# Expert outputs gated and added into x in DRAM tile by tile, in place of a combine stage; filling rows written from SBUF

## The diff under test

The combine stage is gone. Routing writes each row's token number and gate behind its 256 features (`z_rows` is now 258 wide), and stores x from SBUF into `x_sum` in DRAM. In the experts' loop VectorE multiplies y by the gate of its row and adds a bias that ScalarE has multiplied by the gate; GpSimd copies token numbers and gates out of the loaded rows and, for each tile, adds y into `x_sum` by two indirect DMAs that add in DRAM. Two rows of one token can stand in different tiles, so the stores of a tile wait until those of the tile before have landed. After the experts x is loaded back from `x_sum` by the same stage that opens the kernel. The filling rows come from a tile of zeros with a token number past the real ones, stored in three portions of two DMAs from ScalarE's queue during the first attention; before, three DMAs from x in DRAM went out on SyncE's queue.

```diff
-def first_stage(nc, x_sb, shift, rstd, x_in, x_load, ident_load, weights):
+def first_stage(nc, x_sb, shift, rstd, x_in, x_load, turn, plain, weights, tag, nowhere=None):
...
             @block.gpsimd
             def _(pool):
+                if nowhere is not None:
+                    nc.gpsimd.memset(nowhere[:, :, :], 0.0).then_inc(cleared, 1)
+                    pool.wait_ge(cleared, 1)
+                    nc.gpsimd.iota(nowhere[:, :, D], [[P, ST]], base=B * S, channel_multiplier=1,
+                                   allow_small_or_imprecise_dtypes=True).then_inc(cleared, 1)
+                    pool.wait_ge(cleared, 2)
                 weights.blank(nc.gpsimd)
...
-            for dst, src, done in background:
-                sp.dma_start(dst, src).then_inc(done, 16)
...
             def body(b, tasks, before, first, last):
+                if background and isinstance(b, int):
+                    for dst, src, done in background[0 if first else 2 if last else 1]:
+                        nc.scalar.dma_start(dst, src).then_inc(done, 16)
...
+ZW = D + 2
...
+                for b in range(B):
+                    sp.dma_start(x_sum[b * S:(b + 1) * S, :].rearrange("(t p) d -> p t d", p=P),
+                                 x_sb[:, b * TB:(b + 1) * TB, :]).then_inc(x_kept, 16)
+                sp.wait_ge(x_kept, 16 * B)
...
+                nc.gpsimd.iota(z[:, :, D], [[P, NT]], base=0, channel_multiplier=1,
+                               allow_small_or_imprecise_dtypes=True)
...
             for c in range(TOPK * NT):
+                if c == NT:
+                    pool.wait_ge(scattered, 16 * NT)
+                    nc.gpsimd.tensor_copy(first_gate, second_gate[:, :]).then_inc(regated, 1)
+                    pool.wait_ge(regated, 1)
                 nc.gpsimd.indirect_dma_start(z_rows, bass.IndirectOffsetOnAxis(ap=slot[:, c:c + 1], axis=0),
                                              z[:, c % NT, :], None).then_inc(scattered, 16)
...
-            def load_biases(i, r):
-                e = expert_of(i)
-
-                reached(sp, h_made, (i - 1) * HC + 1)
+            def load_b1(i, r):
+                e = expert_of(i)
+                reached(sp, h_made, (i - 1) * HC)
...
-            def load_tokens(i):
-                reached(sp, z_turned, i)
...
+            def load_tokens(i, r):
+                reached(sp, z_turned, i - 1)
+                reached(sp, kept, i - 1)
...
             def body(i, half, r, first, last):
                 ahead = not isinstance(i, int) or i + AHEAD < SLOT_TILES
+                if not last:
+                    load_b1(i + 1, 1 - r)
                 if ahead:
-                    load_tokens(i + AHEAD)
+                    load_tokens(i + AHEAD, r)
                     load_weights(i + AHEAD, r)
                 if not last:
-                    load_biases(i + 1, 1 - r)
-                if not first:
-                    store(i - 1, 1 - r)
+                    load_b2(i + 1, 1 - r)
...
+            def keep(i, half, r):
+
+                pool.wait_ge(z_load[r], half * 16 + 16)
+                reached(pool, y_made, i - 1)
+                pool.sem_inc(past_wait, 1)
+                nc.gpsimd.tensor_copy(token[r][:, :], z[r][:, :, D])
+                nc.gpsimd.tensor_copy(gate[r][:, :], z[r][:, :, D + 1]).then_inc(kept, 1)
+
+            def add_rows(i, r):
+                pool.wait_ge(y_made, i + 1)
+                pool.wait_ge(kept, i + 1)
+                reached(pool, added, i * ST * 16)
+                pool.sem_inc(past_wait, 1)
+                for j in range(ST):
+                    nc.gpsimd.indirect_dma_start(x_sum, bass.IndirectOffsetOnAxis(ap=token[r][:, j:j + 1], axis=0),
+                                                 y[r][:, j, :], None, compute_op=ALU.add).then_inc(added, 16)
+
             def body(i, half, r, first, last):
+                for s in range(1, 2 * PIECES, 2):
+                    if not last:
+                        low_odd(i + 1, 1 - r, s)
+                    if s == 3 and not first:
+                        add_rows(i - 1, 1 - r)
                 if not last:
-                    for s in range(1, 2 * PIECES, 2):
-                        low_odd(i + 1, 1 - r, s)
+                    reached(pool, added, i * ST * 16)
+                    keep(i + 1, half + r, 1 - r)
...
+            def gated_bias(i, half, r):
+                act.wait_ge(b2_load[r], half * 16 + 16)
+                act.wait_ge(kept, i + 1)
+                reached(act, y_made, i - 1)
+                for j in range(ST):
+                    last = nc.scalar.activation(b2_gated[r][:, j, :], b2[r][:, :], ACT.Copy, scale=gate[r][:, j:j + 1])
+                last.then_inc(b2_ready, 1)
+
             def body(i, half, r, first, last):
                 for c in range(HC):
-                    relu(i, r, c)
+                    relu(i, half, r, c)
+                    if c == HC - 1:
+                        gated_bias(i, half, r)
...
             def output(i, half, r):
                 dve.wait_ge(h_used, (i + 1) * HC)
-                reached(dve, y_stored[r], half * 16)
+                dve.wait_ge(b2_ready, i + 1)
+                reached(dve, added, (i - 1) * ST * 16)
                 for j in range(ST):
-                    last = nc.vector.tensor_tensor(y[r][:, j, :], y_bank[r][j][:, 0:D], b2[r][:, :], ALU.add)
+                    last = nc.vector.scalar_tensor_tensor(y[r][:, j, :], y_bank[r][j][:, 0:D], gate[r][:, j:j + 1],
+                                                          b2_gated[r][:, j, :], ALU.mult, ALU.add)
                 last.then_inc(y_made, 1)
...
-def moe_combine(nc, x_sb, shift, rstd, slot, gates, y_rows, weights):
...
-            moe_combine(nc, x_sb, shift, rstd, slot, gates, y_rows, weights)
+            first_stage(nc, x_sb, shift, rstd, x_sum[0:B * S, :].rearrange("(b s) d -> b s d", b=B), x_load, 1, [],
+                        weights, "a1")
```

More of the change, by code:

```diff
@@ L182, in split @@
             self.nc.vector.tensor_tensor(lo, raw[...], hi.bitcast(F32), ALU.subtract)
-def first_stage(nc, x_sb, shift, rstd, x_in, x_load, ident_load, weights):
+def first_stage(nc, x_sb, shift, rstd, x_in, x_load, turn, plain, weights, tag, nowhere=None):
     with ExitStack() as ctx:
-        stats = Stats(nc, ctx, "a0", x_sb, shift, rstd)
+        stats = Stats(nc, ctx, tag, x_sb, shift, rstd)
         weights.stage(ctx)
+        cleared = ctx.enter_context(nc.semaphore(f"cleared_{tag}"))
         with nc.Block() as block:
@@ L195, in _ @@
                                  x_in[b].rearrange("(t p) d -> p t d", p=P)).then_inc(x_load[b], 16)
-                dst, src, done = ident_load
-                sp.dma_start(dst, src).then_inc(done, 16)
+                for dst, src, done in plain:
+                    sp.dma_start(dst, src).then_inc(done, 16)
                 weights.load(sp)
-                sp.wait_ge(done, 16)
+                for _, _, done in plain:
+                    sp.wait_ge(done, 16)
             @block.gpsimd
             def _(pool):
+                if nowhere is not None:
[4 more added lines that the diff above has]
+                    pool.wait_ge(cleared, 2)
                 weights.blank(nc.gpsimd)
@@ L208, in _ @@
                     if t % TB == 0:
-                        dve.wait_ge(x_load[t // TB], 16)
+                        dve.wait_ge(x_load[t // TB], 16 * (turn + 1))
                     stats.of_tile(t)
@@ L1276 @@
 SLOTS = SLOT_TILES * SLOT_TOKENS
+ZW = D + 2
+FILLS = 3
+assert SLOT_TILES % FILLS == 0
 HC = HX // P
@@ L1281, with moe_route @@
 WHOLE = 2.0 ** 23
-def moe_route(nc, x_sb, ident, shift, rstd, route_in, filler_done, z_rows, slot, gates, tile_expert,
-              fp4_in, fp4_kept):
+def moe_route(nc, x_sb, ident, shift, rstd, route_in, filler_done, z_rows, x_sum, tile_expert, fp4_in, fp4_kept):
     router_w, router_b, before_in, expert_in, tile_in = route_in
@@ L1300, in moe_route @@
         tile_id = sb("tile_id", [P, SLOT_TILES])
-        z = sb("z", [P, NT, D])
+        slot = sb("slot", [P, TOPK * NT], U32)
+        z = sb("z", [P, NT, ZW])
+        second_gate = sb("second_gate", [P, NT])
         zT = sb("zT", [P, 2, 2, KD, P])
@@ L1333, in moe_route @@
         scattered = sem("scattered")
+        regated = sem("regated")
+        x_kept = sem("x_kept")
         chain_sem = sem("chain")
         loads = 5
+        first_gate = z[:, :, D + 1]
         with nc.Block() as block:
@@ L1353, in _ @@
                 for t in range(NT):
-                    v.tensor_scalar(z[:, t, :], x_sb[:, t, :], rstd[:, t:t + 1], shift[:, t:t + 1], ALU.mult,
+                    v.tensor_scalar(z[:, t, 0:D], x_sb[:, t, :], rstd[:, t:t + 1], shift[:, t:t + 1], ALU.mult,
                                     ALU.add).then_inc(z_ready, 1)
@@ L1420, in _ @@
                 chain.then(v.tensor_scalar(total_exp[:, :], gap_exp[:, :], 1.0, None, ALU.add))
-                chain.then(v.reciprocal(gates[:, 0:NT], total_exp[:, :]))
```

(91 more changed lines are left out.)

4 lines of the change are left out of this document (removed).

## The computation

```python
def _moe_forward(x, router_w, router_b, w1, b1, w2, b2, top_k=2):
    logits = jnp.einsum('bsd,de->bse', x, router_w) + router_b
    top_vals, top_idx = jax.lax.top_k(logits, top_k)
    keep = jax.nn.one_hot(top_idx, E, dtype=logits.dtype).sum(-2) > 0
    gating = jax.nn.softmax(jnp.where(keep, logits, NEG_INF), axis=-1)
    h = jax.nn.relu(jnp.einsum('td,edh->eth', xf, w1) + b1[:, None, :])
    y = jnp.einsum('eth,ehd->etd', h, w2) + b2[:, None, :]
    out = jnp.einsum('etd,te->td', y, gf)          # gf: the gates

x = x + attention0(layernorm(x), ctx)
x = x + _moe_forward(layernorm(x), ...)            # H = 1024
x = x + attention1(layernorm(x), ctx)
x = x + fp4_network(layernorm(x))
```

## Baseline

| what | value |
|---|---|
| the profiled execution's own time | 2386.95 us |
| its span in the trace | 2385.1 us |
| busy share of the span | PE 76%, DVE 71%, ACT 47%, POOL 34% |
| L1467 POOL scatters `z_rows<-r_z` | 64, 731.7 to 821.3 us, 0.96 us each (median), landing after 2.7 us (median) |
| experts' loop | first load 830.4 us, last y 1327.9 us, 12.2 us per tile |
| L1685 DVE `e_y<-e_y_bank,e_b` | 78, 0.41 us each |
| L1791 POOL gathers `c_got<-y_rows` | 64, 1332.8 to 1415.1 us, 0.95 us each, 0.30 us of issue between two |
| L1805 DVE `x_sb<-c_got,gates,x_sb` (scalar_tensor_tensor) | 64, 0.48 us each |

### Its profile

One profiled execution on the slowest core, in us unless ns is written; L12 is line 12 of the kernel. 1 busy time (PEld: TensorE's weight loads), 2 busy tenths in 40 slices (PEclk: granted clock), 3 DMA queues, 4 the chain that ended last, 5 costly groups with the idle time before them and its releaser, 6 DMA issues. The chain is left out here.

```text
span 2385.1 us, 36905 instructions
## 1 busy us (share of the span) xinstructions
PE 1822.1 (76%) x11268; PEld 1241.3 (52%) x11268; DVE 1701.4 (71%) x2988; ACT 1129.9 (47%) x1680; POOL 800.8 (34%) x526
## 2 busy tenths in 40 slices
PE   1688999998670089999999205888999997488886
PEld 1334444443360079999999203344444443477886
DVE  3466667777538089999999644666767774888885
ACT  1255656665410066666666101555666655233322
POOL 2112222221005644444444561111111100366667
PEclk8579999999855589999999655899999999788888
DMA  4833333333002476666775324334333340100000
GB/s 146 246 98 97 103 101 99 87 81 88 1 2 99 158 251 223 219 219 226 228 227 192 89 86 115 94 100 109 95 85 93 85 107 29 48 10 14 13 13 23
DMA packets 164455, 262.32 MB, mean 110 GB/s; under 512 B 19584, under 2 KB 97152, under 8 KB 164224
## 3 DMA queue, kind: packets, MB, share of 16 engines
q1 hardware_dynamic: 158240, 244.63, 34.9%
q0 software_dynamic: 6144, 16.79, 2.2%
HBM read 183.24 MB, written 87.82 MB: 114 GB/s over the span
## 5 line engine op out<-in xcount | busy, mean ns | idle before, releaser
L630 DVE TENSOR_REDUCE mx_l<-side_bank_l 128x1 f32<-128x512 f32 x1024 | 650.1, 684 | 293.0 <-PE side_bank_l L707 293.0
L578 ACT ACTIVATE probs_l<-s_bank_l 128x1024 f32<-128x1024 f32 x512 | 520.0, 1026 | 356.7 <-PE s_bank_l L802 354.1
L707 PE MATMUL side_bank_l<-ks_l,qs_l 48*128 48x512 f32 x1024 | 430.6, 501 | 85.7 <-DMA ks_l<-rowsK_l 67.7
L707 PEld LDWEIGHTS side_bank_l<-ks_l,qs_l 48*128 48x128 f32 x1024 | 179.3, 199 | 432.8 <-DVE mx_l L630 235.4
L802 PE MATMUL s_bank_l<-qs_l,ks_l 49*128 49x512 f32 x1024 | 348.9, 460 | 40.9 <-DMA qs_l<-mrow_l 39.2
L1613 POOL TENSOR_TENSOR e_w_lo<-e_w_raw,e_w_hi 128x512 fp32r<-128x512 f32 x156 | 219.8, 1409 | 274.1 <-ACT e_w_hi L1634 274.0
L760 PE MATMUL o_bank_l<-probs_l,v_ones_l 128*32 128x512 f32 x2048 | 286.9, 634 | 1.3 <-ACT probs_l L578 0.8
L1647 ACT ACTIVATE e_h_raw<-e_h_bank,e_b 128x256 f32<-128x256 f32 x312 | 148.4, 476 | 162.0 <-PE e_h_bank L1715 90.3
L1634 ACT ACTIVATE e_w_hi<-e_w_raw 128x512 fp32r<-128x512 f32 x312 | 194.4, 625 | 56.3 <-DMA e_w_raw<-w_dram 56.3
L1699 DVE TENSOR_TENSOR e_h_lo<-e_h_raw,e_h_hi 128x256 fp32r<-128x256 f32 x312 | 197.8, 634 | 4.2
L1713 PE MATMUL e_y_bank<-e_w_hi,e_h_hi 128*128 128x256 f32 x624 | 184.1, 295 | 10.2 <-DVE e_h_lo L1699 7.2
(11 more groups left out here) (233 smaller groups left out, 3771.7 us busy)
## 6 DMA issues: line engine op xcount, KB each, us to landing
e_w_raw<-w_dram SPq DMA_DIRECT2D x78, 1024.0 KB, 7.2
qs_l<-rowsQ_l SPq DMA_DIRECT2D x128, 192.0 KB, 3.5
ks_l<-rowsK_l SPq DMA_DIRECT2D x128, 192.0 KB, 4.5
rowsK_l<-k_hi_l SPq DMA_DIRECT2D x64, 256.0 KB
rowsQ_l<-q_hi_l SPq DMA_DIRECT2D x64, 256.0 KB
e_z<-z_rows SPq DMA_DIRECT2D x39, 256.0 KB, 2.7
y_rows<-e_y SPq DMA_DIRECT2D x39, 256.0 KB, 3.4
rowsK_l<-k_lo_l SPq DMA_DIRECT2D x32, 256.0 KB
```

The costliest lines, as they stand in the source:

```text
L578: nc.scalar.activation(probs[:, kt, 2 * pl:2 * pl + 2, :], s_bank[u % 2][:, :, :], ACT.Exp, scale=SCALE).then_inc(exp_done, 1)
L630: nc.vector.tensor_reduce(mx[:, g, at:at + 1], side_bank[bank][:, :], AX_X, ALU.max).then_inc(free["mx"], 1)
L707: nc.tensor.matmul(side_bank[bank][:, :], qs[rows_of, pair, t * P:(t + 1) * P], ks[rows_of, pair, :], start=True, stop=True).then_inc(full ...
```

## Expected

The prediction took GpSimd to bound the combine, VectorE and TensorE together the experts' loop. From 2392 us, minus 64 (combine), plus 10 (loop), plus 3 (scatter) gave 2341 us, between 2315 and 2372.

## Measured

The kernel now needs 0.87% more time.

The changed kernel takes 2414.55 us (median of 4 runs, 2410.59 to 2418.91), beside 2392.64 us for the kernel before (2391.72 to 2397.2). The ratio is 1.0087, with a 95% interval from 1.0072 to 1.0101. The profiled execution took 2410.59 us, its span is 2408.6 us.

What follows compares the result with a forecast made beforehand.

Steps and rivals of the forecast that it cites:

- one term, the loop's: Experts' loop: 10 us longer, 5 from VectorE's slower output operation in 39 tiles, 5 from small GpSimd copies stalling VectorE.
- the stores on GpSimd fit into its idle time (91 of 200 busy): Experts' loop: adding stores go into GpSimd's idle time, with most of a tile of slack; no time charged.
- the two small copies: Experts' loop: two small GpSimd copies per tile may stall VectorE by some tenths, 5 us in all.
- The strongest way to the other side: Experts' loop: adding stores land late beside weight loads, each of 39 tiles waits 2 us, 78 us; kernel about 2419; slower 0.07.
- The combine term: Behind the experts: 95.5 us of combine give way to two stores, some 3 us landing and a 24.2 us reload; 64 gone.
- The scatter with its wait: Scatter ahead of the experts' loop: the wait in its middle costs 3 us, the scatter being on the path.
- The fill: Storing the filling rows: runs beside longer work, cost near zero.

## Looking back

### Why the forecast of 2341 us was wrong

The forecast was 2392 - 64 (combine) + 10 (loop) + 3 (scatter) = 2341 us. The measured time is 2414.55 us, against 2392.64 us before. The main cause is one term, the loop's: two indirect adding stores per tile on GpSimd made the experts' loop 83.6 us longer (497.5 to 581.1 us), where 10 were forecast. With a plain store from SyncE in their place and all else as changed, the kernel took 2323.27 us and a tile 12.21 us, against 14.28 us in the changed kernel and 12.08 us before.

- **The step that failed: "the stores on GpSimd fit into its idle time (91 of 200 busy)".** In GpSimd's own time they do: it is busy 133 of 200 us after. But VectorE, which bounds the loop (198 of 200 us busy before), is held while GpSimd works on tensors, above all in its splits, the subtractions that make the low part of the weights. The forecast had read that from the trace (VectorE's e_h_lo takes 0.41 us alone, 1.39 us beside a split) and charged it to the two small copies alone, at 5 us. With the copies left out from the third tile on the kernel took 2402.33 us, and the loop was 9 us shorter. The stores were charged nothing, and no row showed what they do to VectorE when a split follows them. The one stage that had indirect DMAs beside VectorE's work, the old combine, doesn't show it: there no tensor operation of GpSimd follows them, and VectorE's operations stayed at 0.48 us. In the loop, VectorE's operations of one tile grew from 13.80 to 15.67 us. Of that, 0.12 us is the y operation. Most of the rest is one operation per tile, a cast of 0.28 us that takes 3.87 us, from the middle of the second store through the two splits behind it; that is 3.6 us lost, where two splits apart from a store cost about 2 us together.
- **Theory against this: the adding in DRAM.** Stores that write and don't add gave back 0.72 of the 2.20 us by which a tile had grown (2384.11 us). Adding is dearer on GpSimd (1.92 against 1.47 us a store, mean, beside a busy VectorE), and VectorE's operation behind the stores took 3.87 us with it and 2.95 us without. The larger part of the loss stays without the adding.
- **By number or by place.** One store per tile in place of two took 2361.65 us, 1.14 us a tile less, which looks like a price of each store. The traces speak for the place. With one store VectorE's operation beside the splits took 3.9 us in the tiles where two splits stood directly behind the store and 2.3 us where one did, and these took turns. With two stores and one split behind them it took 2.36 us where the split began within the second store and 1.0 to 1.5 us where it began at the store's end or later, while three splits in a row without a store ahead cost VectorE about 1 us each. Three orders of GpSimd's work kept both stores in the loop. Stores behind all four splits with the copies behind the next tile's first split took 2407.27 us; with the copies behind the third split, 2385.03 us; with the numbers and gates taken early by a third small copy, 2398.28 us. The middle one has its splits apart, but TensorE waits 1.3 us a tile for rows there; without that wait two splits stood behind a store again, and VectorE was held 3.77 us. In these orders GpSimd didn't wait for y in front of the stores, as it did 96.2 of 300 us in the changed kernel, and a tile still took 13.6 to 14.1 us; so the loss doesn't need that wait. Whether some order would make the stores nearly free stays open. So does why the hold begins up to 0.7 us ahead of the split's record, while the store still runs: the runs show that it does, not what holds it.
- **"The strongest way to the other side" gave 2419 us, by stores that land late and make each tile wait 2 us.** The time is close, the mechanism isn't: GpSimd's copies, which wait for the landing, stood idle 0.5 of 300 us in the changed kernel. Landing was a wait only in two of the reordered kernels, where it took 7.3 to 7.4 us (median) and not 4.1: GpSimd stood 90.3 of 300 us with the copies behind the first split, and 26.2 with the third small copy. That the time came near 2414.55 us is luck.
- **The combine term was right in kind and 5 us too large.** 58.6 us went where 64 were forecast. The reload stage took 24.4 us (24.2 forecast); the last y's end to the first load took 11.6 us where 5.5 were reckoned. The stores take 1.55 us each and not 0.95; the larger part is that 7.4 us pass between the second one's end and the first load, where 3 us of landing were reckoned.
- **The scatter with its wait** grew from 89.6 to 95.5 us between first and last issue, 6 us where 3 were forecast. Routing as a whole is 2.1 us longer.
- **The fill was said to cost nothing; it seems to have cost something before.** Routing starts 7.2 us earlier, and TensorE is busy 83.2 of the 100 us from 60 us on, where it was 73.9. Of the change only the fill lies there in that time. It wasn't run alone, there is one trace of each kernel, and kernels that share this part differ by 8 us at that point (647.6 to 655.4), so this is not shown.

In the trace VectorE's e_h_lo takes 0.41 us alone and 1.39 us beside a split, and a cast 0.28 and 1.38 us. The Trainium skill tells of a lock between the two engines in "SBUF — State Buffer", section "Who interferes with whom": a VectorE instruction with two SBUF inputs contends with a GpSimd instruction that reads SBUF, a cast in a 2-port mode with any, and the loser blocks for the whole instruction. The trace agrees. In the other direction, a store takes GpSimd 1.55 us with VectorE idle and 1.92 us (mean) beside it. The same page, section "SBUF: two separate sides", has it that a VectorE operation in a 2-port mode keeps GpSimd from writing the descriptors of a DMA that it issues. The longer stores fit that; no run shows which of VectorE's operations lengthens them. The loss of this kernel, VectorE held from within a store into the tensor work behind it, neither section tells.

### What to carry to other kernels

Idle time of an engine is not free if its work holds the engine that bounds the stage: add up what the bounding engine's operations take beside each kind of the other's work, in the stage where they'll meet. A duration read where the neighbour was idle, or where nothing followed the operation, doesn't carry over to a full loop. What stands directly behind an indirect store counts too: the same split cost VectorE about 1 us apart from a store and up to about 2 us directly behind one. When stores must be indirect, take the gain of the removed stage against their price per tile times the tiles (here 2.07 us times 39, 81 us, against 59 us).

### What the runs showed of the hardware

An indirect store that adds takes GpSimd 1.55 us with VectorE idle, and 1.92 us in the mean beside a busy VectorE. Beside the first store of a pair VectorE's casts kept 0.28 us. From within the last store on, when a tensor operation of GpSimd follows it, VectorE stood until that operation or the run of them was over: 2.36 and 2.35 us (one split), 3.87 us (two stores, two splits), 3.89 us (one store, two splits), 3.77 us (two splits and two copies between), 2.95 us (two splits behind stores that don't add). Without a store ahead, three splits in a row let VectorE through between them: 1.37, 1.36 and 1.78 us, for operations that take 0.42, 0.28 and 0.68 us alone. A copy of 128x2 elements takes GpSimd 0.28 to 0.30 us in the mean (0.2 to 0.7 us) and costs this loop 0.12 us apiece. An adding store landed 4.1 us after its issue in the changed kernel (median) and 7.3 to 7.4 us in the three reordered ones.
